# Norm deviations of the experts by a single power, and two reorderings at flow and in the experts

### Which function is being tuned?

```python
x = x + 0.5 * ffn0(layernorm(x))          # 1
x = x + mixing(layernorm(x))              # 2
x = x + 0.5 * ffn0(layernorm(x))          # 3
x = x + 0.5 * experts(layernorm(x), ...)  # 4
x = x + flow(layernorm(x), ...)           # 5
x = x + 0.5 * experts(layernorm(x), ...)  # 6

def layernorm(x, eps=1e-5): return (x - mean(x)) / sqrt(var(x) + eps)

def experts(x, ...):
    xn = (x - mean(x)) * rsqrt(var(x) + eps) * gamma + beta
    abel = gelu(xn @ abel_w + abel_b)
    w = top-2 softmax of (xn @ gate_w + gate_b), dense over 8 experts
    moe = sum over experts of w[e] * (gelu(xn @ ew1[e] + eb1[e]) @ ew2[e] + eb2[e]), then 3 rotations
    gate = sigmoid([abel, moe] @ gc_w + gc_b)
    return x + abel * (1 - gate) + moe * gate
```

### What was edited?

Four things. (1) In the experts the outer and inner norm's common factor `rr` comes from one power of `v2` = v (1 + eps) + eps^2, which VectorE makes with one more small operation after the variance; the factors of the later in-place update of X (`keep`, `shift`), which had been part of each `rstd_part`, go to a separate `keep_part`, run once for chunk 0 after the second part and once for the rest at the end. (2) In front of flow the four parts are taken in the strided order in which flow reads them, as chunks 0, 1, 2 to 3 and 4 to 7, and ScalarE waits for one part for its chunk 0 instead of three. (3) In flow TensorE no longer waits for the two memsets at its start, but ahead of the first running sum of chunk 0. (4) In the experts the transposes of the chunk before's update go from unit 12 to unit 13 on TensorE, and VectorE's copy of the routing weights (`wT`) from behind `m` and `r` to in front of them.

```diff
--- before.py
+++ after.py
@@ -178,7 +178,6 @@
         halfd = sb("halfd", [P, NT])
         rstd = sb("rstd", [P, NT])
         nbias = sb("nbias", [P, NT])
-        r2 = sb("r2", [P, NT])
         v2 = sb("v2", [P, NT])
         rr = sb("rr", [P, NT])
         nbias2 = sb("nbias2", [P, NT])
@@ -386,6 +385,7 @@
         LN.dve = sem("norm_dve")
         LN.pool = sem("norm_pool")
         LN.rstd = sem("norm_rstd")
+        LN.keep = sem("norm_keep")
         LN.bn = sem("norm_bn")
         FF = Semaphores()
         FF.z = sem("ffn_z")
@@ -705,24 +705,30 @@
                 def link(instruction):
                     norm_chain.link(instruction)
 
-                chunks = (slice(0, 1), slice(1, 2), slice(2, NCH - 1), slice(NCH - 1, NCH))[n]
-                part = lambda whole: chunk_cols(whole[:, :], chunks, number if number == 6 else 0)
-                v, e, h = part(var), part(eps), part(neghalf)
-                link(pool.tensor_tensor(part(veps), v, e, ALU.add))
-                link(pool.tensor_tensor(part(rstd), part(veps), h, ALU.pow))
+                parts = ((0, 1), (1, 2), (2, NCH - 1), (NCH - 1, NCH)) if number != 5 else ((0, 1), (1, 2), (2, 4), (4, 8))
+                part = lambda whole: chunk_cols(whole[:, :], slice(*parts[n]), number if number in STRIDED else 0)
+                h = part(neghalf)
+                if S is MO:
+                    link(pool.tensor_tensor(part(rr), part(v2), h, ALU.pow))
+                    link(pool.tensor_tensor(part(nbias2), part(nmean), part(rr), ALU.mult))
+                else:
+                    link(pool.tensor_tensor(part(veps), part(var), part(eps), ALU.add))
+                    link(pool.tensor_tensor(part(rstd), part(veps), h, ALU.pow))
+                    link(pool.tensor_tensor(part(nbias), part(nmean), part(rstd), ALU.mult))
+                pool.memset(pool_spare[:, :], 0.0).then_inc(LN.rstd, 1)
+
+            def keep_part(number, chunks):
+
+                def link(instruction):
+                    norm_chain.link(instruction)
+
+                part = lambda whole: chunk_cols(whole[:, :], chunks, number if number in STRIDED else 0)
+                link(pool.tensor_tensor(part(veps), part(var), part(eps), ALU.add))
+                link(pool.tensor_tensor(part(rstd), part(veps), part(neghalf), ALU.pow))
                 link(pool.tensor_tensor(part(nbias), part(nmean), part(rstd), ALU.mult))
-                if S is MO:
-
-
-                    link(pool.tensor_tensor(part(r2), part(rstd), part(rstd), ALU.mult))
-                    link(pool.tensor_tensor(part(r2), v, part(r2), ALU.mult))
-                    link(pool.tensor_tensor(part(r2), part(r2), e, ALU.add))
-                    link(pool.tensor_tensor(part(v2), part(r2), h, ALU.pow))
-                    link(pool.tensor_tensor(part(rr), part(rstd), part(v2), ALU.mult))
-                    link(pool.tensor_tensor(part(nbias2), part(nmean), part(rr), ALU.mult))
-                    link(pool.tensor_scalar(part(keep), part(rstd), 0.5, 1.0, ALU.mult, ALU.add))
-                    link(pool.tensor_scalar(part(shift), part(nbias), 0.5, None, ALU.mult))
-                pool.memset(pool_spare[:, :], 0.0).then_inc(LN.rstd, 1)
+                link(pool.tensor_scalar(part(keep), part(rstd), 0.5, 1.0, ALU.mult, ALU.add))
+                link(pool.tensor_scalar(part(shift), part(nbias), 0.5, None, ALU.mult))
+                pool.memset(pool_spare[:, :], 0.0).then_inc(LN.keep, 1)
 
             def low_fold(blocks):
 
@@ -738,6 +744,10 @@
                 for n in range(1 if number == 1 else 0, 4):
                     pool.wait_ge(LN.var, 2 * number - (n < 3))
                     rstd_part(S, number, n)
+                    if S is MO and n == 1:
+                        keep_part(number, slice(0, 1))
+                if S is MO:
+                    keep_part(number, slice(1, NCH))
                 if number == 2:
                     bias_parts()
                 if number == 3:
@@ -899,8 +909,8 @@
             def normalise(c, zp, sem, first, number, tiles=range(TILES)):
 
                 scale, bias = (rr, nbias2) if number in (4, 6) else (rstd, nbias)
-                if tiles[0] == 0 and isinstance(c, int) and c < first + 3:
-                    parts = (3, 4, 4) if number == 5 else (1, 2, 4)
+                parts = (1, 2, 3, 4) if number == 5 else (1, 2, 4)
+                if tiles[0] == 0 and isinstance(c, int) and c < first + len(parts):
                     act.wait_ge(LN.rstd, 4 * (number - 1) + parts[c - first])
                 for t in tiles:
                     tile = tile_of(c - first, t, number)
@@ -1182,9 +1192,9 @@
 
                 chunks = slice(NCH - 1, NCH) if last else slice(1 if number == 1 else 0, NCH - 1)
                 dve.wait_ge(LN.bn, NCH * number - 1 - (not last))
-                variance_of(chunks, number if number == 6 else 0, LN.var)
-
-            def variance_of(chunks, number, sem):
+                variance_of(chunks, number if number == 6 else 0, LN.var, number in (4, 6))
+
+            def variance_of(chunks, number, sem, twice=False):
 
                 part = lambda whole: chunk_cols(whole, chunks, number)
                 col = lambda k: part(stats[:, :, k:k + 1].rearrange("p t o -> p (t o)"))
@@ -1197,7 +1207,11 @@
                 TS(nm, nm, 0.5, None, ALU.mult).then_inc(LN.dve, 1)
                 norm_chain.n += 1
                 link(STT(out=m, in0=m, scalar=0.25, in1=m, op0=ALU.mult, op1=ALU.mult))
-                STT(out=v, in0=v, scalar=1.0 / P, in1=m, op0=ALU.mult, op1=ALU.add).then_inc(sem, 1)
+                last = STT(out=v, in0=v, scalar=1.0 / P, in1=m, op0=ALU.mult, op1=ALU.add)
+                if twice:
+                    link(last)
+                    last = TS(part(v2[:, :]), v, 1.0 + LN_EPS, LN_EPS * LN_EPS, ALU.mult, ALU.add)
+                last.then_inc(sem, 1)
 
             def ahead(S, first, number):
                 if number > 1:
@@ -1340,12 +1354,16 @@
                             if u == ZADD[0]:
                                 dve.wait_ge(S.z, i + 2)
                                 if isinstance(i, int) and i < first + 1:
-                                    dve.wait_ge(LN.rstd, 4 * number - (3 if i + 1 == first else 0))
+                                    dve.wait_ge(LN.keep, number - (3 if i + 1 == first else 2))
                             k = tile_of(i + 1 - first, ZADD.index(u), number)
                             tile, c = X[:, bass.ds(k * P, P)], bass.ds(k, 1)
                             last = TS(tile, tile, keep[:, c], shift[:, c], ALU.mult, ALU.add)
                             if u == ZADD[-1]:
                                 last.then_inc(S.zadd, 1)
+                        if lead and u == 10:
+                            dve.wait_ge(S.wpT, i + 2)
+                            after(dve, S.wd, 16 * i)
+                            dve.tensor_copy(mo.wT[0:E, n, :], bank[7][0:E, :]).then_inc(S.wT, 1)
                         if lag and u == 10:
 
                             dve.wait_ge(S.tg, i)
@@ -1387,10 +1405,6 @@
                                 finish_x(i - 1, first, bank[6][:, :], 0.5, S.x, i + CREDIT)
                             else:
                                 add_to_x(i - 1, first, bank[6][:, :], 0.5, S.x, number)
-                        if lead and u == 10:
-                            dve.wait_ge(S.wpT, i + 2)
-                            after(dve, S.wd, 16 * i)
-                            dve.tensor_copy(mo.wT[0:E, n, :], bank[7][0:E, :]).then_inc(S.wT, 1)
                 pipeline(dve, first, NCH, step)
 
             def flow(S, first, number):
@@ -1693,7 +1707,7 @@
                                 last = mm(bank[7][:, t * E:(t + 1) * E], mo.xn[:, t * P:(t + 1) * P], gate_g[:, :],
                                           start=True, stop=True)
                             last.then_inc(S.logits, 1)
-                        if lag and u == 12:
+                        if lag and u == 13:
                             pe.wait_ge(S.r, i)
                             for t in range(TILES):
                                 tok = slice(t * P, (t + 1) * P)
@@ -1713,7 +1727,6 @@
 
             def flow(S, first, number):
                 pe.wait_ge(S0.bias_rows, CH // (2 * P) + 2 * TILES)
-                pe.wait_ge(S.init, 2)
                 G = TILES * HEADS
 
                 def tile(t):
@@ -1805,6 +1818,8 @@
                         last.then_inc(S.ccp, 1)
                     if a < NCH:
                         pe.wait_ge(S.sig, 2 * a + 2)
+                        if a == 0:
+                            pe.wait_ge(S.init, 2)
                         running(1, fl.qk[:, a % 2, :], fl.cum1).then_inc(S.c1, 1)
                     if 0 <= c:
                         states(c, 3)
```

### What does the profiler show before the change?

The page is one execution under the profiler, slowest core; times in us unless marked ns, Lnnn a source line. Parts: engine busy times, 40 slices in busy tenths (PEclk is TensorE's granted clock), DMA queues, the critical chain, the costliest instruction groups (busy, mean ns, idle before and its releaser), DMA issues.

```text
span 993.6 us, 14108 instructions
## 1 busy us (share of the span) xinstructions
PE 859.8 (87%) x3853; PEld 462.2 (47%) x3862; DVE 714.8 (72%) x1537; ACT 637.9 (64%) x1153; POOL 603.3 (61%) x608
## 2 busy tenths in 40 slices
PE   7999768758957999999995788888886899999997
PEld 6865333344533444444442345555543344444443
DVE  6956569984656878788862377777775788778774
ACT  3168589977846888878773333444323787778884
POOL 2065686667578676766674364444447766666674
PEclk9989797879988999999997799999997999999999
DMA  8000000000002222222200000000000312222220
GB/s 216 12 1 0 1 0 1 0 1 2 0 0 86 86 87 86 85 85 85 85 1 1 0 1 0 1 1 1 1 0 8 137 43 83 95 96 96 96 96 22
DMA packets 27406, 42.10 MB, mean 42 GB/s; under 512 B 5320, under 2 KB 19036, under 8 KB 27356
## 3 DMA queue, kind: packets, MB, share of 16 engines
q1 hardware_dynamic: 27356, 41.52, 12.6%
HBM read 39.15 MB, written 2.36 MB: 42 GB/s over the span
## 4 chain that ended last, share of the span: by engine, by line
PE 43%; DVE 19%; issue 17%; POOL 10%; ACT 8%; DMA 1%; SPq 1%; DVEq 0%; ACTq 0%; POOLq 0%
PE bank L1487 10%; PE bank L1489 10%; PE bank L1488 10%; POOL arena L810 5%; DVE arena L1333 3%; PE bank L1723 3%; ACT bank L1003 3%; POOL rstd L712 1%; PE bank L1574 1%; ACT arena L995 1%; DVE arena L1376 1%; PE bank L1693 1%; DVE arena L1375 1%; DVE stats L1175 1%; PE bank L1730 1%
## 5 line engine op out<-in xcount | busy, mean ns | idle before, releaser
L790 POOL TENSOR_TENSOR arena<-arena 128x512 f16<-128x512 f32 x256 | 294.7, 1163 | 126.0 <-ACT arena L995 124.6
L1333 DVE TENSOR_TENSOR arena<-bank,arena 128x512 f32<-128x512 f32 x256 | 172.5, 685 | 78.1 <-ACT bank L1003 61.6
L995 ACT ACTIVATE arena<-arena 128x512 f16<-128x512 f32 x256 | 160.7, 628 | 74.9 <-DVE arena L1333 74.8
L1003 ACT ACTIVATE bank<-bank,eb 128x512 f32<-128x512 f32 x256 | 166.6, 655 | 18.4 <-PE bank L1489 18.1
L817 POOL TENSOR_TENSOR arena<-arena 128x512 f32<-128x512 f32 (+1 forms) x24 | 32.6, 1370 | 117.3 <-DVE arena L1451 89.9
L1487 PE MATMUL bank<-arena,ew1hi 128*128 128x512 f16 x256 | 98.6, 385 | 1.9 <-DVE arena L1333 1.9
L1488 PE MATMUL bank<-arena,ew1hi 128*128 128x512 f16 x256 | 98.6, 385 | 0.0
L1489 PE MATMUL bank<-arena,ew1lo 128*128 128x512 f16 x256 | 98.0, 383 | 0.0
L1487 PE MATMUL bank<-arena,ew2hi 128*128 128x512 f16 x256 | 97.4, 380 | 0.1
L1488 PE MATMUL bank<-arena,ew2hi 128*128 128x512 f16 x256 | 97.4, 380 | 0.0
L1489 PE MATMUL bank<-arena,ew2lo 128*128 128x512 f16 x256 | 97.3, 380 | 0.0
(11 more groups left out here) (275 smaller groups left out, 1881.5 us busy)
## 6 DMA issues: line engine op xcount, KB each, us to landing
arena<-wrows SPq DMA_DIRECT2D x64, 512.0 KB, 5.3
X<-in_L_attn_x_dram SPq DMA_DIRECT2D x8, 256.0 KB, 4.4
out_dram<-X SPq DMA_DIRECT2D x8, 256.0 KB, 6.8
arena<-in_L_ffn_ew_dram SPq DMA_DIRECT2D x2, 512.0 KB, 6.7
arena<-in_L_ffn_ew_dram SPq DMA_DIRECT2D x1, 1024.0 KB
wrows<-arena SPq DMA_DIRECT2D x16, 16.0 KB
arena<-in_L_ffn_gens_dram SPq DMA_DIRECT2D x1, 192.0 KB, 2.5
arena<-in_L_ffn_w_gate_dram SPq DMA_DIRECT2D x1, 192.0 KB, 2.9
```

Of the source, the lines that this page charges most:

```text
L790: pool.tensor_tensor(mo.hlo[:, u % 8, :], mo.hw[:, u % 4, :], mo.hhi[:, u % 8, :], ALU.subtract).then_inc(S.hlo, 1)
L995: A(mo.hhi[:, u % 8, :], mo.hw[:, u % 4, :], ACT.Copy).then_inc(S.hhi, 1)
L1003: A(bank[MM1_BANK[u]][:, :], bank[MM1_BANK[u]][:, :], ACT.Gelu, scale=1.0 / WS, bias=eb1[:, u:u + 1]).then_inc(S.gelu, 1)
L1333: TT(mo.hw[:, u % 4, :], bank[MM1_BANK[u]][:, :], mo.wB[:, p, u // EB, :], ALU.mult)\
```

### How long did it take before?

| | before |
|---|---|
| median of 3 runs | 995.16 us (993.72 to 996.0) |
| profiled execution, its own time | 995.28 us |
| its span | 993.6 us |
| TensorE (PE) busy | 859.8 us, 87% |
| VectorE (DVE) busy | 714.8 us, 72% |
| ScalarE (ACT) busy | 637.9 us, 64% |
| GpSimd (POOL) busy | 603.3 us, 61% |
| granted TensorE clock, mean | 0.944 |

### Did it help?

Faster: a run takes 1.6% less time than it did.

The changed kernel takes 977.98 us (median of 4 runs, 977.31 to 981.59) against 994.66 us (median of 4 runs, 993.72 to 996.0): a ratio of 0.9835, 95% interval 0.981 to 0.986, so 16.7 us faster. The profiled execution took 978.51 us, its span is 976.7 us.

A forecast was written before the change was run, and what follows sets the result against it. Bounds: GpSimd's chain at the experts' start, TensorE's waits at flow's start, TensorE in the experts' steady state. 3.1 + 0.5 + 5 + 6 = 14.6 us gained, so 980.5 us, range 973 to 989.

The forecast's parts named there:

- Steady state: Experts, blocks 4 and 6, bound by TensorE: its wait for `r`, 0.85 us a chunk, some 12 us, goes; half counted, 6 us.
- Flow's start: Start of block 5: TensorE's transposes, copy, projections and sigmoids run beside the 6.5 us it waited for; 5 us gained.
- Block 4's start: First experts block: GpSimd's chain of eleven operations shrinks to about 1.5 us, VectorE adds about 0.2 us; 3.1 us less.
- Block 6's start: Second experts block: GpSimd is done with flow while the other engines finish the last chunk, so only 0.5 us gained.
- The feared loss: Both experts blocks: later transposes delay VectorE's addition at unit 13, some 1.2 us a chunk; 998 us, slower given 0.04.

### Why the prediction came close, and which steps were off

The kernel became 16.7 us faster, to 977.98 us; forecast were 980.5 us and 14.6 us. The cause is idle time of TensorE that the change removed in three places: 8.3 us in the experts' steady state, 5.3 us at flow's start and 3.4 us at block 4's start, 17.0 us by cutting both traces at the same instructions.

- **Steady state, told as 6 us: mis-sized in two factors that partly cancelled; 8.3 us.** The prediction counted 0.85 us of TensorE's idle time ahead of the update's transposes in every chunk, some 12 us over both experts blocks, and halved that since ScalarE is nearly as loaded as TensorE. In the trace before, only six of the seven chunks between the first and the eighth update wait, 5.1 us in each block, 10.2 us in all. All of it went, and the stretch from the first to the eighth update became 3.47 us shorter in block 4 and 4.83 in block 6. What came back elsewhere is 2.2 us, a fifth and not half: ahead of the gate's products 1.4 us in block 4 where 0.3 stood (1.2 of it ended by ScalarE) and 0.1 in block 6 where 0.3 stood, and ahead of the `abhi` product, a matmul in unit 12 of a chunk's 16 units, 0.6 and 0.7 us where none stood. That leaves 8.0 us of idle time removed; the other 0.3 stand in TensorE's busy times.
- **How that gain comes about was told too simply.** The prediction took the later transposes and the earlier copy of the routing weights as two helps for `r`, the result of VectorE that the update's transposes read. VectorE's copy takes 0.67 us, and in front it makes `r` later. With the copy alone in front, the idle time ahead of the transposes grew from 5.1 to 8.7 us in block 4 (from 0.87 to 1.47 in a chunk), and the kernel took 994.09 us. With the transposes alone moved, TensorE waited at unit 12 for the copy instead, 8.6 us in block 4 ahead of the `abhi` product, and the kernel took 989.84 us. The time from the first to the eighth update, summed over both blocks, is 371.4 us with neither move, 376.8 with the copy alone, 375.3 with the transposes alone and 363.1 with both. In the kernel before, unit 12 needs two results from VectorE, `r` and the copy; the pair takes `r` out of that unit and makes the copy first in line.
- **Flow's start, told as 5 us: right in sum (5.28), and that by luck, as two terms were missing and pull in opposite directions.** The prediction held that TensorE, no longer waiting for GpSimd's two memsets, would run its transposes and what follows beside GpSimd's work. It put the last part of the deviations at 1.8 us, as before; in strided order it has 16 columns instead of 4, its power takes 2.91 us instead of 1.01, and the memsets end 8.0 us after the last addition to X instead of 6.0. And it gave the reordering no part in the gain: with the contiguous order the moved wait brings only 1.28 us (12.11 us from the last addition to the first running sum, against 13.39 before), since ScalarE's normalisation of chunk 0 still waits for three parts; with the strided order and the wait at its old place the stretch is 15.69 us, 2.30 worse than before. With both it is 8.11. In the changed kernel's trace TensorE still idles 1.21 us there for the memsets; setting the sums ahead of the last part might remove that, which was not tried. It would not always help: with the norms' form of before put back, TensorE ran its transposes and projections at a lower clock there, reached the running sum 8.33 us after the addition and did not wait for the memsets.
- **Block 4's start, told as 3.1 us: right up to TensorE's transposes; 2.71 us to the first product with the routing weights, and 0.72 more up to the first update that was not in the sum.** The one power in place of eleven operations brought the transposes 3.14 us forward; 0.4 of that was lost as the transfer of the routing weights took 4.21 us instead of 3.81. Behind that, GpSimd is done earlier with its remaining parts and holds up the first low halves less: TensorE's idle time ahead of the `ebw` product, the first of the second layer, fell from 3.6 to 0.5 us, but 2.4 us ahead of the next chunk's routing transposes came in its place. With the norms' form of before put back the two stretches were 20.33 and 29.08 us, against 20.17 and 29.22 in the kernel before and 17.46 and 28.50 with the change.
- **Block 6's start, told as 0.5 us: nothing.** In the kernel before GpSimd had chunk 0's factors ready at 752.77 us, 6.1 us before flow's last addition to X (758.85), so its chain held up nothing. The stretch from that addition to the first product became 1.3 us longer, and it follows TensorE's clock: 13.70 us at a granted clock of 0.75 in the kernel before, 13.53 at 0.75 with flow's wait for the memsets put back, 14.75 at 0.60 with the norms' form of before put back, 14.97 at 0.56 with the change. Eight gate products there took 1.06 us at a granted clock of 1.00 and 1.87 at 0.50. The Trainium skill, "TensorE: Matmul & The Clock Gate", section "What's actually happening", says that the clock has two levels, 1.2 and 2.4 GHz, and that the granted one follows how busy the engine has been lately; the changed kernel's trace agrees, as the lower level shows up at flow's end (0.80 on the mean, TensorE busy 26.6 of 36.0 us) and not in flow's middle (1.00, 112.9 of 126.0 us).
- **The feared loss, VectorE's addition to X held up by the later transposes, did not come:** in the steady state of both experts blocks VectorE's idle time ahead of that addition is 0.0 us.

Not settled: blocks 1 to 3, where all these kernels run the same work up to the last variance, ended between 283.4 and 287.8 us in the traces of the kernel before, the changed one and the five with a part put back. This spread, with that of the clock, is why single parts of 2 to 4 us were read from their stretch and not from the whole time. Why the routing weights' transfer at block 4's start is 0.4 us longer with the single power is open too.

### What carries over to other kernels?

An engine that needs two results of another engine at one point gained nothing here when only one of the two moves was made; move one consumer away and put the other result first, and count what the reordering costs the one put behind. When a wait is moved to its true consumer, look at what the awaited engine does ahead of the signal, since splitting its work in another way can make the last piece longer. Where parts are worth less than the spread of the whole time, cut the traces at the same instructions and compare stretches.

### What did the runs show of the hardware?

GpSimd's power costs by the column, where its products hardly do. It took 1.02 us for 4 columns, 1.64 for 8, 2.91 for 16, 3.54 for 20 and 4.81 for 28, about 0.39 us and 0.158 us for each column (an estimate from 4 and 28 columns), while a product took 0.21 us for 4 and 0.24 to 0.34 for 28. The columns are not all: the power that makes the inner norm's deviation took 4.17 us for 20 columns in block 4 of the kernel before and 3.57 in its block 6, and why is not shown. At flow's start the number of columns in the part that ends last, 16 instead of 4, set that part's time. The rows of the 28 columns in the changed kernel:

```profile
748.55 4.81 POOL L727 TENSOR_TENSOR rstd<-veps,neghalf 128x28 f32<-128x28 f32 x1
753.43 0.34 POOL L728 TENSOR_TENSOR nbias<-nmean,rstd 128x28 f32<-128x28 f32 x1
```
